# First stacks issued from three queues in a reordered prologue, and a separate program for the last batch's second layer

### Which function is being tuned?

```python
# layer 0: 8 heads of 32
q, k, v = split_heads(x @ Wq.T + bq), split_heads(x @ Wk.T + bk), split_heads(x @ Wv.T + bv)
s = einsum('bhqd,bhkd->bhqk', q, k) / sqrt(32)
attn = softmax(where(adj == 0, -inf, s), axis=-1)
x = ln(x + merge_heads(attn @ v) @ Wo.T + bo)
# layer 1: one graph attention head of 128, a = (a[0], a[1])
h = x @ W                                       # 512 x 128
e = leaky_relu(h @ a[0] + (h @ a[1]).T, 0.2) + NEG * (1 - adj)
out = softmax(e, axis=-1) @ h
x = ln(x + concat([out, h], axis=-1))
```

### What was edited?

In the prologue the 24 stacks of heads 0 to 3 are issued from three queues (SyncE 8, ScalarE 8, GpSimd 8) once q and k of the first tile are there; heads 4 to 7 are all SyncE's (24). Wo is turned into another bank, later. VectorE makes the low part of k before the first mask constant, and its masks of steps 0 and 1 and the first reciprocal come ahead of the column sums for `w1`; those of step 2 stay behind them. For the last batch each engine has its own `last_layer1`: h in two halves in two banks; the leaky relu is one ScalarE pass and one VectorE pass (the minimum with a second broadcast plus a column of h) with no GpSimd subtraction; and the product, layer norm and store go tile by tile.

```diff
         def wait_stacks(eng, head, batches_stacked):
-            wait(eng, stacked[head], (6 * batches_stacked - 2) * 16)
+            by_pool = 2 if head < G else 0
+            wait(eng, stacked[head], (6 * batches_stacked - by_pool) * 16)
...
# SyncE
-            for head in range(H):
-                sp.wait_ge(qk_hi_done, 2 * (head // G) + 2)
-                sp.wait_ge(qk_lo_done, 2 * (head // G) + 2)
+            sp.wait_ge(qk_hi_done, 2)
+            sp.wait_ge(qk_lo_done, 2)
+            for head in range(G):
+                stack_rows(sp, head, *Q_ROWS, (0, 2), stacked)
+            sp.wait_ge(qk_hi_done, 4)
+            sp.wait_ge(qk_lo_done, 4)
+            for head in range(G, H):
                 stack_rows(sp, head, *Q_ROWS, (0, 1, 2), stacked)
-                stack_rows(sp, head, *K_ROWS, (2,), stacked)
+                stack_rows(sp, head, *K_ROWS, (0, 1, 2), stacked)
...
-                    wait(sp, z_normed, 4 * b)
-                    sp.dma_start(out_view[b - 1], z[:, :, :]).then_inc(stored, 16)
+                    for t in range(T):
+                        wait(sp, z_normed, 4 * (b - 1) + t + 1)
+                        sp.dma_start(out_view[b - 1][:, t, :], z[:, t, :]).then_inc(stored, 16)
# TensorE, prologue
             qk_tile(1, 1, m0)
+            pe.wait_ge(qk_lo_done, 2)
+            v_half(0, m1)
+            scores(0, 0, 0, 0)
+            scores(0, 0, 0, 1)
+            pe.wait_ge(qk_lo_done, 3)
+            v_half(1, m2)
             pe.wait_ge(s_wo_rows, 16)
...
-            pe.wait_ge(qk_lo_done, 3)
-            v_half(0, m1)
-            v_half(1, m2)
-            pe.wait_ge(w_hi_done, 4)
-            for g in range(SCORE_LEAD):
+            for g in range(1, SCORE_LEAD):
                 for s in range(2):
                     scores(g, g, 0, s)
+            pe.wait_ge(w_hi_done, 4)
# TensorE, last batch
+            def last_layer1(c):
+                pv(U // G - 1, c)
...
+                out_projection(1, 0)
+                out_projection(1, 1)
+                wait(pe, p1t_copied, 4 * c)
+                pv1(1, m2)
+                for half, bank in ((0, m1), (1, m2)):
...
+                    x1_transposed(half, bank)
+                    wait(pe, x1t_copied, 2 * c + half + 1)
...
+                    for i in range(2):
...
+                            mm = nc.tensor.matmul(tail_h[half][:, i, :], x1t[:, k, rows], w1[:, k, :], ...)
+                    mm.then_inc(h_done, 1)
...
+                for bank in tail_neigh:
+                    for t in range(T):
...
+                        mm = nc.tensor.transpose(bank[:, t * P:(t + 1) * P], h[:, t, O1 + 2:O1 + 3].broadcast_to([P, P]), ...)
+                    mm.then_inc(neigh_done, 1)
...
+                for t in range(T):
+                    wait(pe, p1_done, 4 * c + t + 1)
+                    p1_transposed(t, tail_p1[t])
+                    wait(pe, p1t_copied, 4 * c + t + 1)
...
+                    for kt in range(T):
+                        mm = nc.tensor.matmul(tail_z[t], p1t[:, t, kt * P:(kt + 1) * P], h[:, kt, 0:O1], ...)
+                    mm.then_inc(pv1_done, 1)
# ScalarE, prologue
             qk_hi(0, 1, k_hi, 0, bias_k, m1)
+            act.wait_ge(qk_hi_done, 2)
+            stack_rows(nc.scalar, 0, *Q_ROWS, (1,), stacked)
+            stack_rows(nc.scalar, 0, *K_ROWS, (2,), stacked)
             qk_hi(0, 2, q_hi, 1, bias_q, m2)
+            stack_rows(nc.scalar, 1, *Q_ROWS, (1,), stacked)
+            stack_rows(nc.scalar, 1, *K_ROWS, (2,), stacked)
             qk_hi(0, 3, k_hi, 1, bias_k, m0)
+            for head in (2, 3):
+                stack_rows(nc.scalar, head, *Q_ROWS, (1,), stacked)
+                stack_rows(nc.scalar, head, *K_ROWS, (2,), stacked)
+            for s in range(2):
+                exponential(0, 0, s)
             act.wait_ge(w_turned, 4)
# ScalarE, last batch
+                for t in range(T):
+                    nc.scalar.activation(edge[:, t, :], tail_neigh[0], ACT.Identity, bias=h[:, t, O1:O1 + 1], scale=ALPHA
+                                         ).then_inc(edges_done, 1)
+                edge_exponential(c, 0)
+                for t in range(T):
+                    if t + 1 < T:
+                        edge_exponential(c, t + 1)
+                    p1t_copy(c, t, tail_p1[t])
# VectorE, prologue
             qk_low(0, 0, q_lo, q_hi, 0, bias_q, m0)
+            qk_low(0, 1, k_lo, k_hi, 0, bias_k, m1)
             dve.wait_ge(s_adj, 16)
             nc.vector.tensor_scalar(mask0[:, :, :], adj_in, 0, HUGE, ALU.is_equal, ALU.mult)
-            qk_low(0, 1, k_lo, k_hi, 0, bias_k, m1)
-            nc.vector.tensor_scalar(mask1[:, :, :], adj_in, NEG, -NEG, ALU.mult, ALU.add)
             qk_low(0, 2, q_lo, q_hi, 1, bias_q, m2)
             qk_low(0, 3, k_lo, k_hi, 1, bias_k, m0)
+            nc.vector.tensor_scalar(mask1[:, :, :], adj_in, NEG, -NEG, ALU.mult, ALU.add).then_inc(adj_read, 1)
+            dve.wait_ge(adj_read, 1)
+            for s in range(2):
+                mask(0, 0, s)
             dve.wait_ge(s_v_bias, 16)
             v_add(0, 0, m1)
             v_add(0, 1, m2)
+            for s in range(2):
+                mask(1, 1, s)
+            reciprocal(0, 0)
             dve.wait_ge(s_w1, 16 * 2)
...
-            for g in range(LEAD):
+            for g in range(2, LEAD):
                 for s in range(2):
                     mask(g, g, s)
-            for g in range(NORM_LEAD):
-                reciprocal(g, g)
# VectorE, last batch
+            def last_edge(c, t):
...
+                nc.vector.scalar_tensor_tensor(edge[:, t, :], tail_neigh[1], h[:, t, O1 + 3:O1 + 4], edge[:, t, :],
+                                               ALU.add, ALU.min).then_inc(leaky_done, 1)
...
+                last_edge(c, 0)
+                for t in range(T):
+                    if t + 1 < T:
+                        last_edge(c, t + 1)
+                    edge_mask(c, t)
+                for t in range(T):
+                    last_tile(c, t)      # reciprocal, z, statistics and moments of one tile
# GpSimd
-            pool.wait_ge(qk_hi_done, 4)
-            pool.wait_ge(qk_lo_done, 4)
-            for head in range(H):
+            pool.wait_ge(qk_hi_done, 2)
+            pool.wait_ge(qk_lo_done, 2)
+            for head in range(G):
                 stack_rows(nc.gpsimd, head, *K_ROWS, (0, 1), pool_stacked)
...
+                first_norm(c, 0)
+                first_norm(c, 1)
+                second_norm(c - 1, 0)
+                second_norm(c - 1, 1)
+                right_output(c)
+                for t in range(T):
...                                      # rstd and z of one tile
```

More of the change, by code:

```diff
@@ L135, in gat_kernel @@
         h_bank = m0[:, 0:3 * (O1 + 4)].rearrange("p (t o) -> p t o", t=3)
-        wo_turned = s_bank[:, 0, :]
         x0_banks = [pt_bank[:, c, :, :].rearrange("p k q -> p (k q)") for c in range(C)]
+        wo_turned = x0_banks[0]
+        tail_h = [s_bank[:, half, 0:2 * (O1 + 4)].rearrange("p (t o) -> p t o", t=2) for half in range(2)]
+        tail_neigh = x0_banks
+        tail_p1 = (m0, m1, m2, o_bank)
+        tail_z = (s_bank[:, 0, 0:P], s_bank[:, 1, 0:P], x0_banks[1][:, 0:P], x0_banks[0][:, 0:P])
         w_loaded = [sem(f"w_loaded{m}") for m in range(3)]
@@ L153, in gat_kernel @@
         consts_done = sem("consts_done")
+        adj_read = sem("adj_read")
         w1_steps = sem("w1_steps")
@@ L163, in gat_kernel @@
         stacked = [sem(f"stacked{head}") for head in range(H)]
-        pool_stacked = [sem(f"pool_stacked{head}") for head in range(H)]
+        pool_stacked = [sem(f"pool_stacked{head}") for head in range(G)]
         v_done = sem("v_done")
@@ L242, in wait_stacks @@
         def wait_stacks(eng, head, batches_stacked):
-            wait(eng, stacked[head], (6 * batches_stacked - 2) * 16)
-            if isinstance(batches_stacked, int) and batches_stacked == 1:
+            by_pool = 2 if head < G else 0
+            wait(eng, stacked[head], (6 * batches_stacked - by_pool) * 16)
+            if head < G and isinstance(batches_stacked, int) and batches_stacked == 1:
                 eng.wait_ge(pool_stacked[head], 2 * 16)
@@ L307, in iteration @@
                 if not has_main:
-                    wait(sp, z_normed, 4 * b)
-                    sp.dma_start(out_view[b - 1], z[:, :, :]).then_inc(stored, 16)
+                    for t in range(T):
+                        wait(sp, z_normed, 4 * (b - 1) + t + 1)
+                        sp.dma_start(out_view[b - 1][:, t, :], z[:, t, :]).then_inc(stored, 16)
             batches(sp, iteration)
-            sp.wait_ge(stored, 16 * B)
+            sp.wait_ge(stored, 16 * (B - 1 + T))
         @block.tensor
@@ L469, in _ @@
             }
+            def last_layer1(c):
+                pv(U // G - 1, c)
+                wait(pe, ot_done, 4 * c + 4)
+                wait(pe, y_done, 2 * c + 1)
+                out_projection(1, 0)
[3 more added lines that the diff above has]
```

(122 more changed lines are left out.)

### What does the profiler show before the change?

The page is one execution under the profiler, slowest core; times in us unless marked ns, Lnnn a source line. Parts: engine busy times, 40 slices in busy tenths (PEclk is TensorE's granted clock), DMA queues, the critical chain, the costliest instruction groups (busy, mean ns, idle before and its releaser), DMA issues.

```text
span 872.2 us, 25394 instructions
## 1 busy us (share of the span) xinstructions
PE 836.3 (96%) x6992; PEld 696.6 (80%) x6992; DVE 758.0 (87%) x2327; ACT 752.2 (86%) x1829; POOL 635.0 (73%) x870
## 2 busy tenths in 40 slices
PE   6998999999999999999999999999999999999873
PEld 5686888888888888888888888888888888888563
DVE  5788799989989998998999899899989989998834
ACT  3876998989899898989989898998989899898933
POOL 2746667787786778778677877867787786778944
PEclk9799999999999999999999999999999999999996
DMA  6413142332314233241323324142332414232000
GB/s 197 118 47 98 40 101 60 99 95 68 100 57 102 57 100 92 66 102 57 100 59 99 93 66 101 56 102 60 99 94 64 102 57 102 60 96 74 25 26 24
DMA packets 56399, 70.15 MB, mean 80 GB/s; under 512 B 13488, under 2 KB 31536, under 8 KB 56368
## 3 DMA queue, kind: packets, MB, share of 16 engines
q1 hardware_dynamic: 55856, 68.73, 29.2%
q0 software_dynamic: 512, 1.05, 0.5%
HBM read 11.01 MB, written 8.39 MB: 22 GB/s over the span
## 4 chain that ended last, share of the span: by engine, by line
PE 89%; ACT 3%; SPq 3%; issue 1%; DMA 1%; DVE 1%; POOL 0%; ACTq 0%; POOLq 0%; DVEq 0%
PE pt_bank L359 24%; PE s_bank L352 14%; PE o_bank L375 13%; PE m L419 7%; PE m L384 6%; PE m L325 5%; PE m L327 5%; PE m L326 5%; PE m L400 3%; PE m L413 3%; SPq L254 3%; PE m L392 2%; PE m L320 2%; ACT probs L601 1%; PE m L407 1%
## 5 line engine op out<-in xcount | busy, mean ns | idle before, releaser
L1008 POOL TENSOR_SCALAR probs<-probs,rden 128x512 f32<-128x512 f32 x512 | 355.2, 706 | 135.3 <-DVE rden L780 133.9
L601 ACT ACTIVATE probs<-probs,row_min 128x512 f32<-128x512 f32 x512 | 381.4, 746 | 10.5 <-DVE row_min L774 10.5
L774 DVE CUSTOM_DVE_ANT_0 probs<-s_bank,mask 128x512 f32<-128x512 f32 x512 | 337.2, 683 | 38.3 <-PE s_bank L352 34.8
L359 PE MATMUL pt_bank<-ident,probs 128*128 128x128 f32 x2048 | 268.8, 274 | 2.4 <-ACT pt L608 2.3
L359 PEld LDWEIGHTS pt_bank<-ident,probs 128*128 128x128 f32 x2048 | 240.7, 141 | 28.9 <-POOL probs L1008 4.0
L352 PE MATMUL s_bank<-k_stack,q_stack 96*128 96x512 f32 x512 | 207.4, 461 | 8.2 <-DMA k_stack<-k_hi 4.2
L608 ACT COPY pt<-pt_bank 128x512 f32<-128x512 f32 x256 | 153.8, 601 | 42.4 <-PE pt_bank L359 42.2
L786 DVE COPY pt<-pt_bank 128x512 f32<-128x512 f32 x256 | 175.5, 686 | 5.8 <-PE pt_bank L359 5.5
L375 PE MATMUL o_bank<-pt,v_cur 128*32 128x256 f32 x2048 | 124.1, 383 | 0.0
L352 PEld LDWEIGHTS s_bank<-k_stack,q_stack 96*128 96x128 f32 x512 | 90.5, 192 | 40.6 <-issue 22.9
L1037 POOL TENSOR_TENSOR edge<-edge,p1t 128x512 f32<-128x512 f32 x64 | 83.3, 1303 | 37.8 <-ACT p1t L618 36.8
(11 more groups left out here) (79 smaller groups left out, 1277.5 us busy)
## 6 DMA issues: line engine op xcount, KB each, us to landing
q_stack<-q_hi SPq DMA_DIRECT2D x256, 64.0 KB, 2.0
k_stack<-k_hi SPq DMA_DIRECT2D x248, 64.0 KB, 2.0
x_in<-in_x_dram SPq DMA_DIRECT2D x16, 512.0 KB, 3.3
q_stack<-q_lo SPq DMA_DIRECT2D x128, 64.0 KB, 2.0
out_dram<-z SPq DMA_DIRECT2D x16, 512.0 KB, 2.9
k_stack<-k_lo SPq DMA_DIRECT2D x120, 64.0 KB, 2.0
probs<-in_adj_dram SPq DMA_DIRECT2D x1, 1024.0 KB, 7.2
k_stack<-k_hi POOLq DMA_DIRECT2D x8, 64.0 KB, 2.6
```

The costliest lines, as they stand in the source:

```text
L359: mm = nc.tensor.transpose(pt_bank[:, s, kt, :], probs[:, u % RING, s, kt * P:(kt + 1) * P], ident[:, :])
L601: nc.scalar.activation(p, p, ACT.Exp, bias=row_min[:, u % RING, s:s + 1], scale=-1.0, accum_out=den[:, u % RING, s:s + 1]).then_inc(exp_do ...
L774: nc.vector.tensor_tensor_reduce(probs[:, u % RING, s, :], s_bank[:, s, :], mask0[:, 2 * place(u)[1] + s, :], 1.0, TOP, ALU.add, ALU.min, ...
L1008: nc.gpsimd.tensor_scalar(p, p, rden[:, u % RING, s:s + 1], 1.0, ALU.mult, ALU.mult).then_inc(normed, 1)
```

### How long did it take before?

| what | value |
|---|---|
| time, median of 3 runs (lowest to highest) | 873.4 us (872.89 to 873.74) |
| profiled execution: its own time / span of the trace | 874.21 / 872.2 us |
| PE, DVE, ACT, POOL busy | 836.3, 758.0, 752.2, 635.0 us |
| chain that ended last: PE, ACT, SyncE's queue | 89%, 3%, 3% |
| 22 to 27 us: PE busy, granted clock | 3.30 of 5 us, 0.50 |
| 27 to 822 us: PE busy, granted clock | 788.68 of 795 us, 1.00 |
| 850 to 860 us: PE busy, granted clock | 4.81 of 10 us, 0.52 |
| 860 to 872.2 us: PE busy, granted clock | 3.89 of 12.2 us, 0.78 |

### What did the forecast say?

TensorE was taken as busy almost without a gap from 27 to 822 us, so only the two ends would change: 873.4 - 1.2 (start) - 5.9 (end) = 866.3 us, range 862.8 to 869.8.

### What happened to the run time?

New time over old: 0.9926, so faster.

| what | before | changed |
|---|---|---|
| time, median of 6 (lowest to highest) | 873.6 us (872.89 to 876.76) | 867.84 us (864.45 to 870.1) |
| ratio to before, 95% interval | | 0.9926 (0.9899 to 0.9954) |
| profiled execution: own time / span | 874.21 / 872.2 us | 864.45 / 862.6 us |
| mean granted clock, profiled execution | 0.982 | 0.992 |
| mean granted clock, its six executions | | 0.981 to 0.992 |

The kernel is faster by 5.8 us by the medians. The ratio weighs all executions and is not the quotient of the medians; by it the gain is 6.5 us (4.0 to 8.8). The profiled execution was the fastest of the six, so the two traces differ by more than the times do: 9.6 us, of which 1.1 stand at the first product with v, 1.8 are added before the last product of the last batch, 0.2 up to the last x1 copy, and 6.5 behind it.

A forecast was written before the change was run, and what follows sets the result against it.

The forecast's parts named there:

- 1.2 us at the start: Prologue: head 3 lands near 21, VectorE then holds step 3's scores to about 26.1 us; about 1.2 us kept.
- 5.9 us at the end: Last batch's layer 1: h in halves, leaky relu without GpSimd, and tile-by-tile product, norm and store together save 5.9 us.
- h in halves: End: half of sixteen h matmuls (3.72 us) moved ahead, so the broadcast begins about 1.5 to 2 us earlier.
- the leaky relu: End: four GpSimd subtractions (5.83 us) become VectorE passes of about 0.7 us; exponentials follow some 2 us sooner.
- the work tile by tile: Very end: four matmuls, a one-tile norm and a quarter of the store replace eight matmuls and two-tile norm: 2 us.
- The forecast's way to 876 us: Start and end: first exponentials held up 3 us, last four tiles a half-clock ping-pong; about 876 us, slower chance 0.03.
- The middle slides as a whole: From 27 to 822 us: TensorE is busy almost without a gap, its code unchanged, so the stretch shifts as a whole.

### Why was the prediction right in its sum, and where its terms were off?

The forecast was 866.3 us (range 862.8 to 869.8), 7.1 us less than before, made of 1.2 us at the start and 5.9 us at the end; measured were 867.84 us, 5.8 us less by the medians (6.5 by the ratio), and 867.8 in a second set of executions.

**The main cause: the last batch's layer 1 has its own, shorter program.** With the new end alone the kernel took 4.5 us less than the one before by the ratio (2.8 to 6.3), of 6.5 for the whole change; by the medians it is 3.9 of 5.8. With the new start alone it took 0.9 us less by the ratio, which is not clear of nothing (1.9 less to 0.3 more). In all four traces with the new end unaltered the stretch from the last x1 copy to the end took 22.1 to 22.2 us; in the two with the old end 28.7. This was forecast as the larger part, and was right. In the traces the end won more than forecast, 6.5 us against 5.9, while the times gained less. That the sum came out as near as it did is in part luck.

**The terms of the end.** The forecast gave 1.5 to 2 us to h in halves, 2 to the leaky relu, 2 to the work tile by tile. The traces have 3.0, 1.7 and 1.8. The first was too small because the forecast took half of the sixteen h products' 3.72 us, which is their time at half clock; the eight that are left ran at the full clock in every trace (1.18 us). The third was taken from eight matmuls at the low clock, 1.8 us, but that is the clock of the first pair of tiles: in the old trace the very last pair took 2.07 us, against 1.17 for the last tile now. What won there is norm and store, 1.2 us each. From first transpose to last product the new trace is 0.6 us longer than the old one. That is not the price of the tile-by-tile order: put back to pairs of tiles, with the rest of the new end kept, this stage took 11.4 us instead of 11.1, the whole end 25.0 us instead of 22.2, and the kernel 870.78 us.

**What was feared.** The forecast's way to 876 us was a first exponential held up by 3 us and a ping-pong of transpose, copy and product at half clock. The first exponential began at 19.07 us, against 21.66 before. The ping-pong did come, but only its first tile's product ran at half clock (2.08 us); the other three took 1.16 or 1.17.

**What the leaky relu won.** Of its 1.7 us, 0.9 are the VectorE mask of the first tile, which had run beside GpSimd's subtractions, and about 0.55 are the second ScalarE pass. The GpSimd pass itself was hardly worth anything: 1.45 us lay between its start and the mask, and now two VectorE passes, of the first two tiles, take 1.33 us in its place. The masks in the timelines, first tile before, first and third tile after:

```profile
851.46 1.58 DVE L818 CUSTOM_DVE_ANT_0 edge<-edge,mask 128x512 f32<-128x512 f32 x1 [9.14 <-POOL edge L1037]
```

```profile
844.69 0.68 DVE L906 CUSTOM_DVE_ANT_0 edge<-edge,mask 128x512 f32<-128x512 f32 x1
...
847.23 1.09 DVE L906 CUSTOM_DVE_ANT_0 edge<-edge,mask 128x512 f32<-128x512 f32 x1
```

The Trainium skill (GPSIMD Engine Reference, section 1, Specifications) says that GpSimd shares its interfaces to SBUF with VectorE, and that they contend when VectorE has two SBUF inputs. This case's traces agree: the other three masks of the old end took 1.74 us each beside GpSimd, and in the new end the third mask, whose first half still runs beside a GpSimd addition, took 1.09. That GpSimd slows the masks was part of the forecast. The old leaky relu was not tried alone inside the new end, so its 1.7 us rest on the two timelines.

**The start: the mechanism was right, its size was not.** The forecast said that VectorE would take over from the DMA issues and that only 1.2 us would be left, with the scores of step 3 ending at 26.1 us. VectorE did take over (head 3 had landed at 22.1 us, forecast near 21, and TensorE waited for VectorE until 25.43), but they ended at 26.74, against 27.25 before. The step that missed is the last mask of step 2, forecast for 25.6 us and ended at 25.9, as early as before the change: the sums for w1, 1.9 us by the old trace, took 2.5, since two of the four fell into GpSimd's normalization of the first probabilities and took 0.65 us each instead of 0.29; and the scores behind them ran at half clock (1.31 us for two, where they take 0.7 at the full one). The times of the new start alone (0.9 us less, from 1.9 less to 0.3 more) neither confirm nor exclude the 1.2 us of the forecast. With the sums moved behind the masks of step 2 the scores of step 3 ended 1.7 us earlier, but only 0.1 us of it was left at the first product with v (0.7 if both traces are counted from their first scores), and the time was the same, 867.28 us. A likely reason, not shown by a run of its own, is that VectorE has the same work either way and the first steps go at its pace.

**"The middle slides as a whole."** Its order and its waits did. Yet it was 1.8 us shorter in the trace of the changed kernel. Before the change the granted clock was at its lower level, 1.2 instead of 2.4 GHz, after TensorE's wait of 2.5 us near 70 us; after the change it stayed at the upper level through nearly the same wait. This does not belong to the change: two kernels that differ from the changed one only in the last batch's layer 1, one by idle transposes for TensorE and one by the work in pairs of tiles, had the low clock there (0.57 from 72 to 76 us), while both traces of the changed kernel had none (1.00); and with the old prologue and the new end it was absent too. The forecast had no term for it. The Trainium skill (TensorE: Matmul & The Clock Gate, Part 1, What's actually happening) says that the clock's monitor runs freely against the kernel, so that executions of one kernel differ in where the clock changes. The traces agree: two of the changed kernel had low stretches at 26 to 30 us and 816 to 822 us in one, and at 18 to 34 us with none at 817 in the other.

**Where the rest of the trace's gain went.** By the traces 9.6 us were won, by the medians 5.8. Executions of the changed kernel have mean clocks from 0.981 to 0.992, and in the first set the lower the clock the longer the time: 864.45 us at 0.992, 870.1 at 0.981. In the second set this holds only roughly (865.33 us at 0.989, 867.84 at 0.991, 871.5 at 0.982). The one that was traced is the fastest. With identity transposes, which nothing reads, in TensorE's waits of the last layer 1 all six executions had 0.990 or more, the end took 20.75 us instead of 22.2, and the median fell by 2.3 us on the same chip. So the clock in the sparse end is a cost, 1.4 us of it seen in a trace. That the executions of 870 us lose their time there is likely by this, but not shown, since none of them was traced.

### What carries over to other kernels?

Give the last iteration of a pipelined loop its own program: alone, it is a chain of latencies, and every pass, the size of its last tile and the size of its last store count in full, while in the loop they were hidden. At the start, look for what would end last once the named wait is gone; here stacks that landed 3.9 us earlier (22.1 against 26.0 us) became 1 us or less, and reordering VectorE's work moved the scores but not the time. Before a term of 1 or 2 us is read off two traces, compare the granted clock of each short stretch (a mean over hundreds of microseconds hides a spell of 4), and split the change into kernels that are timed apart.

### What did the runs show of the hardware?

- After like waits of TensorE the clock fell in some executions and not in others. Near 70 us, behind a wait of 1.88 to 2.50 us, it fell in five of eight traces; the longest wait (2.50 us) and the shortest (1.88 us) are both among the five, and waits of 2.00, 2.11 and 2.19 us were followed by the full clock. Waits of 0.77 and 1.51 us in the last batch were followed by a full clock with the old end (two traces) and by a half clock with the new end in five of six traces, although the code there is the same. It cost 0.2 us: the stretch from the product near 72 us to the last one took 758.11 us with the low clock near 817 and 757.89 without, in the two traces of the changed kernel. Why the new end goes with it stays open.
- Filling TensorE's waits with transposes that nothing reads kept the granted clock at 1.00 from 840 to 860 us (0.83 and 0.91 in the two traces without it) and made the kernel faster, 865.46 against 867.8 us, though it gives TensorE more work.
- The last store of 128 KB landed 1.7 us after its issue, and the span ended 2.1 us after it; for the one of 512 KB these were 3.0 and 3.35 us.
- A VectorE sum of two SBUF tiles over 128 columns took 0.29 us alone and 0.65 beside GpSimd. A mask of scores, which reads one of its inputs from the score bank, took 0.69 us beside GpSimd (at 26.31 us) and 0.68 alone (at 20.76 us).
